# Fourth stream, branch input and layer norm's end on VectorE; low parts and beta on GpSimd

### What does this kernel compute?

```python
# layer 0, on h = einsum('bct,bcd->bdt', x, W[condition])
H_res  = sinkhorn_log(h_norm @ W_res.T + base, num_iters=50, tau=0.1)   # 4x4 for each row
H_pre, H_post = softmax(...), softmax(...)                              # 4 for each row
x_pre  = einsum('btnc,btn->btc', h_streams, H_pre)                      # the branch input
y      = x_pre @ W_branch
x1     = x + einsum('btij,btjc->btic', (1 - g) * I + g * H_res, h_streams) + y * H_post
# layer 1, on x1
s      = relu(x1 @ W1) ** 2 @ down_w + routed(x1)
out    = x1 + (s - mean(s)) * rsqrt(var(s) + eps) * gamma + beta
```

### What does the change do?

VectorE mixes all four streams (20 fused operations for each tile instead of 15), and for each quarter forms the branch input from 32 operations on 128x128, after the softmaxes. The layer norm's end becomes two fused operations on VectorE: (z - mean) * gamma right after the statistics, and z * rstd + x1 once GpSimd has delivered rstd. GpSimd adds beta to x1 right after it has taken the low part of a tile, and no longer does last_stream, branch_input and finish. Semaphores and the waits on them follow.

```diff
 # GpSimd
-            def branch_input(q, par):
-                ...
-            def add_beta(t):
-                pool.tensor_tensor(x1[:, t, :], x1[:, t, :], betab[:, :], ALU.add).then_inc(beta_ok, 1)
-            def finish(n, t):
-                s = t % 4
-                pool.wait_ge(nrm_ok, n + 1)
-                pool.tensor_tensor(z[:, s, :], z[:, s, :], gammab[:, :], ALU.mult).then_inc(fin_step, 1)
-                ...
-                pool.tensor_tensor(x1[:, t, :], x1[:, t, :], z[:, s, :], ALU.add).then_inc(out_ok, 1)
             def low_row(q, t):
                 ...
+                pool.wait_ge(lo_ok, QT * q + t + 1)
+                pool.tensor_tensor(x1[:, t, :], x1[:, t, :], betab[:, :], ALU.add).then_inc(beta_ok, 1)
-            def last_stream(q, t, par, y=None):
-                ...
             def quarter(q, more, prepares):
                 n = QT * q
-                for t in range(GT, QT):
-                    last_stream(q, t, par)
                 inverse_deviation(n, 0)
-                add_beta(0)
-                finish(n, 0)
                 inverse_deviation(n + 1, 1)
                 low_rows(q, 1)
-                ...
-                if more:
-                    branch_input(q + 1, 1 - par)
                 for t in range(2, GT):
                     inverse_deviation(n + t, t)
                 ...
                 inverse_deviation(n + 4, 4)
                 inverse_deviation(n + 5, 5)
-                for t in range(GT):
-                    ahead(t)
-                ...
+                if more:
                     low_rows(q + 1, 0)
                 ...
 # VectorE
+            def branch_input(q, par):
+                dve.wait_ge(smx_ok, q + 1)
+                hold()
+                for n in range(NS):
+                    if n:
+                        dve.wait_ge(xp_st, XP * q + n)
+                    for t in range(QT):
+                        src, c = h[:, par, t, n * P:(n + 1) * P], coef[:, t, 16 + n:17 + n]
+                        if n:
+                            i = v.scalar_tensor_tensor(xpre[:, t, :], src, c, xpre[:, t, :], ALU.mult, ALU.add)
+                        else:
+                            i = v.tensor_scalar(xpre[:, t, :], src, c, None, ALU.mult)
+                    i.then_inc(xp_st if n < NS - 1 else xpre_ok, 1)
             def mixing(q, t, par, y=None):
                 ...
                 for j in range(NS + 1):
-                    for i in range(DS):
+                    for i in range(NS):
                         mixing_step(q, t, par, j, i)
             def iterations_and_mixing(q, c, t, par):
                 ...
                     sink_op(k % 6, slice(0, QT)).then_inc(sk, NG)
-                    if k < MIX:
-                        mixing_step(q, t, par, k // DS, k % DS)
+                    mixing_step(q, t, par, k // NS, k % NS)
+                for k in range(6 * UNROLL, MIX):
+                    mixing_step(q, t, par, k // NS, k % NS)
             def norm(q, t):
                 ...
-                dve.wait_ge(out_ok, n + 1)
                 ...
+                dve.wait_ge(ln_ok, n + 1)
+                hold()
+                v.scalar_tensor_tensor(z[:, t % 4, :], z[:, t % 4, :], mv[:, t % 4, 0:1], gammab[:, :],
+                                       ALU.subtract, ALU.mult).then_inc(ln, 1)
             def normalise(q, t):
-                dve.wait_ge(dev_ok, QT * q + t + 1)
+                n = QT * q + t
+                dve.wait_ge(dev_ok, n + 1)
+                dve.wait_ge(beta_ok, n + 1)
+                dve.wait_ge(ln, 2 * n + 2)
                 hold()
-                v.tensor_scalar(z[:, t % 4, :], z[:, t % 4, :], mv[:, t % 4, 0:1], lnr[:, t % 2, 1:2],
-                                ALU.subtract, ALU.mult).then_inc(nrm_ok, 1)
+                v.scalar_tensor_tensor(x1[:, t, :], z[:, t % 4, :], lnr[:, t % 2, 1:2], x1[:, t, :],
+                                       ALU.mult, ALU.add).then_inc(out_ok, 1)
             def quarter(q, par, more):
                 ...
                 norm(q, 0)
                 if more:
                     softmaxes(q + 1)
+                    branch_input(q + 1, 1 - par)
                 normalise(q, 0)
```

More of the change, by code:

```diff
@@ L187, in adaln_ffn @@
         out_ok = sem("out_ok")
-        fin_step = sem("fin_step")
         dev_step = sem("dev_step")
@@ L219, in adaln_ffn @@
         mix = sem("mix")
-        m3_st, mixed3 = sem("m3_st"), sem("mixed3")
         mixed = sem("mixed")
         ln = sem("ln")
-        dev_ok, nrm_ok = sem("dev_ok"), sem("nrm_ok")
+        dev_ok = sem("dev_ok")
         ln_ok = sem("ln_ok")
-        DS = NS - 1
-        MIX = DS * (NS + 1)
-        M3 = 5
+        MIX = NS * (NS + 1)
         SKA = 5
@@ L260, in adaln_ffn @@
         ABSORB_AT = 1
-        Z = 4
-        POST, SMX, XP, COEF, AB = 11, 2, 6, 3, 3
+        Z = 2
+        POST, SMX, XP, COEF, AB = 11, 2, 3, 3, 3
         block = ctx.enter_context(nc.Block())
@@ L386, in _ @@
             diagonals(1)
-            def branch_input(q, par):
[L390 to L401, removed]
             def inverse_deviation(n, t):
-                if t > GT:
-                    pool.wait_ge(nrm_ok, n - 1)
+                pool.wait_ge(out_ok, Z + n - 1)
                 pool.wait_ge(ln_ok, n + 1)
@@ L410, in inverse_deviation @@
                 pool.tensor_tensor(lnr[:, t % 2, 1:2], lnr[:, t % 2, 0:1], mhalf[:, 0:1], ALU.pow).then_inc(dev_ok, 1)
-            def add_beta(t):
-                pool.tensor_tensor(x1[:, t, :], x1[:, t, :], betab[:, :], ALU.add).then_inc(beta_ok, 1)
-            def finish(n, t):
-                s = t % 4
-                pool.wait_ge(nrm_ok, n + 1)
-                pool.tensor_tensor(z[:, s, :], z[:, s, :], gammab[:, :], ALU.mult).then_inc(fin_step, 1)
-                pool.wait_ge(beta_ok, n + 1)
-                pool.wait_ge(fin_step, n + 1)
-                pool.tensor_tensor(x1[:, t, :], x1[:, t, :], z[:, s, :], ALU.add).then_inc(out_ok, 1)
             for n in range(len(SPLIT)):
@@ L465, in _, with quarter @@
-            branch_input(0, 0)
             inverse_rms(1, 2 * L0T, 0)
             inverse_rms(1, 2 * L0T, 1)
-            for t in range(GT):
[L469 to L472, removed]
             pool.wait_ge(ld_late, 16 * 3)
-            def quarter(q, par, more, prepares):
-                y = RING + YT + LOOPT * q
+            low_rows(0, 0)
+            def quarter(q, more, prepares):
                 n = QT * q
-                def ahead(t):
-                    if more:
-                        last_stream(q + 1, t, 1 - par, y)
-                for t in range(GT, QT):
-                    last_stream(q, t, par)
@@ L485, in quarter @@
                 inverse_deviation(n, 0)
-                add_beta(0)
-                finish(n, 0)
                 inverse_deviation(n + 1, 1)
                 low_rows(q, 1)
-                add_beta(1)
-                finish(n + 1, 1)
-                if more:
-                    branch_input(q + 1, 1 - par)
                 for t in range(2, GT):
                     inverse_deviation(n + t, t)
-                    add_beta(t)
-                    finish(n + t, t)
                 if prepares:
@@ L499, in quarter @@
                     diagonals(q + 2)
-                for t in range(GT, QT):
-                    add_beta(t)
                 inverse_deviation(n + 4, 4)
                 inverse_deviation(n + 5, 5)
-                for t in range(GT):
-                    ahead(t)
-                    if more and not prepares and t:
-                        low_row(q + 1, t - 1)
-                if prepares:
+                if more:
                     low_rows(q + 1, 0)
-                elif more:
-                    low_row(q + 1, GT - 1)
@@ L515, in quarter @@
                 inverse_deviation(n + 6, 6)
-                finish(n + 4, 4)
                 inverse_deviation(n + 7, 7)
-                for t in range(GT + 1, QT):
-                    finish(n + t, t)
             with pool.Fori(0, NQ - 2) as q:
-                quarter(q, q % 2, True, True)
-            quarter(NQ - 2, (NQ - 2) % 2, True, False)
-            quarter(NQ - 1, (NQ - 1) % 2, False, False)
+                quarter(q, True, True)
+            quarter(NQ - 2, True, False)
+            quarter(NQ - 1, False, False)
         @block.tensor
@@ L809, in high_row @@
                 act.wait_ge(mixed, QT * q + t + 1)
-                act.wait_ge(mixed3, QT * q + t + 1)
                 s = slice(t % GT * P, t % GT * P + P)
@@ L928, in hold @@
             def hold():
-                spot[0] += 1
+                spot[0] = 1 + spot[0] % 79
                 return v.memset(held[:, spot[0]:spot[0] + 1], 0.0)
@@ L1065, in softmaxes @@
             def softmaxes(q):
-                if not isinstance(q, int) or q:
-                    dve.wait_ge(mixed3, QT * q)
                 dve.wait_ge(sk_act, SKA * q + 1)
@@ L1104, in mixing_step @@
                 if j:
```

(17 more changed lines are left out.)

### What does the profiler show before the change?

The page is one execution under the profiler, slowest core; times in us unless marked ns, Lnnn a source line. Parts: engine busy times, 40 slices in busy tenths (PEclk is TensorE's granted clock), DMA queues, the critical chain, the costliest instruction groups (busy, mean ns, idle before and its releaser), DMA issues.

```text
span 866.8 us, 14272 instructions
## 1 busy us (share of the span) xinstructions
PE 755.6 (87%) x3066; PEld 521.2 (60%) x3066; DVE 703.0 (81%) x3157; ACT 246.5 (28%) x468; POOL 424.7 (49%) x546
## 2 busy tenths in 40 slices
PE   5888989028999999869999999699999879999993
PEld 3763457027757857557568585585686438657751
DVE  7899999999997999889979998799979996812013
ACT  2251336013313425323133163220332023223300
POOL 3123364267049707591298055932890459457005
PEclk9998989557999999979998999889989969999998
DMA  8211041000030200030221000300010002001001
GB/s 249 92 42 57 0 152 67 0 0 1 2 110 26 62 2 2 0 98 0 63 71 61 1 0 0 99 1 12 27 57 6 1 1 99 0 13 37 0 1 48
DMA packets 20201, 33.81 MB, mean 39 GB/s; under 512 B 3976, under 2 KB 5128, under 8 KB 20128
## 3 DMA queue, kind: packets, MB, share of 16 engines
q1 hardware_dynamic: 20128, 33.06, 11.7%
HBM read 24.66 MB, written 8.39 MB: 38 GB/s over the span
## 4 chain that ended last, share of the span: by engine, by line
PE 42%; DVE 35%; issue 16%; POOL 2%; DVEq 2%; ACT 1%; DMA 0%; POOLq 0%; ACTq 0%
PE sb L529 16%; PE ub L529 15%; DVE x L1109 9%; PE rb L529 9%; DVE uv L1138 5%; DVE red L1137 4%; DVE uv L1133 3%; DVE red L1131 3%; DVE kt L1129 2%; PE tb L529 2%; DVEq L1145 2%; DVE kt L1135 1%; DVE bst L1215 1%; DVE z L1213 1%; DVE lz L1083 1%
## 5 line engine op out<-in xcount | busy, mean ns | idle before, releaser
L529 PE MATMUL sb<-dn,rT 128*128 128x512 f32 x512 | 234.3, 604 | 0.0
L1109 DVE SCALAR_TENSOR_TENSOR x<-h,coef,x 128x128 f32<-128x128 f32 x384 | 164.9, 474 | 5.5 <-issue 4.8
L358 POOL TENSOR_TENSOR held<-none 128x1 f32<-128x1 f32 x84 | 20.8, 248 | 297.7 <-DVE mv L1218 230.2
L529 PEld LDWEIGHTS sb<-dn,rT 128*128 128x128 f32 x512 | 96.8, 192 | 101.1 <-issue 98.6
L529 PE MATMUL ub<-x1T_hi,w_hi 128*128 128x512 f32 x256 | 79.0, 434 | 19.3 <-ACT rT L883 13.5
L1137 DVE TENSOR_REDUCE red<-kt 128x16 f32<-128x64 f32 (+1 forms) x356 | 82.3, 267 | 2.5 <-DVE red L1137 0.9
L883 ACT ACTIVATE rT<-ub 128x512 f32<-128x512 f32 x64 | 38.2, 597 | 137.7 <-PE ub L529 137.6
L1213 DVE TENSOR_TENSOR z<-sb,rts 128x512 f32<-128x512 f32 x32 | 21.5, 671 | 67.8 <-issue 44.5
L529 PE MATMUL ub<-x1T_hi,w_lo 128*128 128x512 f32 x256 | 75.7, 421 | 0.0
L529 PE MATMUL ub<-plus,x1T_lo 128*128 128x128 f32 x128 | 30.2, 364 | 50.2 <-ACT x1T_lo L756 26.1
L529 PE MATMUL ub<-x1T_lo,w_hi 128*128 128x512 f32 x256 | 73.1, 410 | 0.0
(11 more groups left out here) (194 smaller groups left out, 1418.7 us busy)
## 6 DMA issues: line engine op xcount, KB each, us to landing
xin<-in_x_dram SPq DMA_DIRECT2D x32, 256.0 KB, 4.4
x<-in_x_dram SPq DMA_DIRECT2D x32, 256.0 KB, 2.7
out_dram<-x SPq DMA_DIRECT2D x32, 256.0 KB, 2.0
dn<-in_L_ffn_up_w_dram SPq DMA_DIRECT2D x1, 2048.0 KB, 10.2
dn<-in_L_ffn_down_w_dram SPq DMA_DIRECT2D x1, 2048.0 KB, 10.0
h<-in_L_cond_weight_dram SPq DMA_DIRECT2D x1, 1024.0 KB, 9.4
z<-in_L_ffn_fc_w_dram SPq DMA_DIRECT2D x2, 512.0 KB, 8.2
rT<-in_L_cond_weights_dram SPq DMA_DIRECT2D x4, 64.0 KB, 4.9
```

The costliest lines, as they stand in the source:

```text
L529: return nc.tensor.matmul(o, lhsT=l, rhs=r, start=start, stop=stop)
L1109: v.scalar_tensor_tensor(xs, src, c, xs, ALU.mult, ALU.add).then_inc(mix, 1)
```

### What were the times without the change?

| | before |
|---|---|
| median of the runs | 870.4 us |
| the profiled execution, its time | 868.55 us |
| the profiled execution, its span | 866.8 us |
| granted TensorE clock, mean | 0.918 |
| PE busy | 755.6 us (87%) |
| DVE busy | 703.0 us (81%), 3157 instructions |
| POOL busy | 424.7 us (49%), 546 instructions |
| ACT busy | 246.5 us (28%) |
| mixing on DVE, 128x128 from h, 384 operations (L1109) | 164.9 us, mean 474 ns |
| normalise on DVE, 128x512, 32 operations (L1226) | 29.6 us, mean 926 ns |
| the chain that ended last | PE 42%, DVE 35%, issue 16%, POOL 2% |

### Faster or slower?

Change in run time: +2.7%.

The changed kernel takes 894.5 us (median of four runs, 891.4 to 896.5) against 871.35 for the kernel before: ratio 1.0269, 95% interval 1.0219 to 1.0318. It is slower by 23 us, where 18 us less was forecast. The profiled execution took 891.4 us, with a span of 889.6.

The account below looks back on a forecast made before the run. VectorE's path bounds the quarter, TensorE's 168 us close below; after the change TensorE holds it. Two quarters 7 us less each, third 1 less, before the loop 2 more, end 5 less: 18 less, 852 us, range 838 to 865.

Parts of the forecast that it names:

- mixing is slow because GpSimd works beside it: Four tiles mixed ahead: without GpSimd's fourth stream in SBUF, 80 operations at 0.27 us take 21.6 us, where 60 take 28.
- the branch input's size: VectorE's added work per quarter: 32 branch-input operations at 0.27 us, 8.6 us of about 18 us added.
- its waits have room for it: VectorE's waits per quarter, 5.7 us for the absorb step and 5.4 for late deviations, can take its added busy time.
- the quarter held at 170 us by TensorE: Loop quarters: the period falls from about 177 to about 170 us, TensorE's limit; 7 us less in each of two.
- some 9 us: Per quarter, VectorE's other operations beside a busy GpSimd shrink by this much, estimated by the ratio 1.48 against 0.54 us.
- The new pass with gamma: Layer norms on VectorE: eight more passes over 128x512 per quarter at the present normalise's 0.54 us, 4.3 us added.
- VectorE's busy time: Per quarter, from 158.8 us, it rises by only about 3 us after added work and faster operations.
- Ahead of the loop: Before the loop, the branch input costs 8 us and faster mixing returns 6: 2 us more.
- The third quarter: This quarter has no such slack as the two loop quarters: 1 us less.
- The end: At the kernel's end, three tiles no longer pass through GpSimd: 5 us less.
- The other side as the prediction named it: Mixing stays slow: 72 new operations cost 0.47 us, VectorE passes 177 us, kernel about 890; slower overall had chance 0.10.

### Why was the prediction wrong?

**The main cause.** The branch input, 32 operations that GpSimd did beside VectorE at little cost, became 8.6 us of VectorE's own time in every quarter, and most of that stood where nothing hides it. With the branch input alone put back on GpSimd the kernel took 876.2 us instead of 894.5: 18 of the 23 us. With 21 of its 32 operations left out and nothing moved it took 871.95. The second cause is GpSimd's queue: beta between the low parts put the deviation of a quarter's seventh tile behind 14 us of work, and VectorE waited 9.2 us for it. With beta added later as well as the branch input back, the kernel took 863.0 us, 13 less again, and 0.7% less than the kernel before (869.9 us beside these runs). Undoing both is worth 31 us, more than the 23 lost: the rest of the change gains 7 to 8, with faster mixing among it.

TensorE's clock doesn't make the loss by itself. Its mean granted clock was 0.918 before and 0.905 after; with beta alone added later it was 0.917, and the kernel still took 887.7 us.

**Right: mixing is slow because GpSimd works beside it.** The prediction put the mixing of four tiles ahead at 21.6 us for 80 operations, where 60 had taken 28. It took 22.3 (530.4 to 552.7 us, in a loop quarter). VectorE's timeline after, one tile; 16 operations at the pace of 0.27 us:

```profile
535.88 4.29 DVE L1034 SCALAR_TENSOR_TENSOR x<-h,coef,x 128x128 f32<-128x128 f32 x16
540.09 1.14 DVE L1034 SCALAR_TENSOR_TENSOR x<-ybr,coef,x 128x128 f32<-128x128 f32 x4
```

The Trainium skill, "SBUF — State Buffer", section "Who interferes with whom", states that a VectorE instruction with two SBUF inputs contends with a GpSimd instruction that reads SBUF, and one with at most one SBUF input, outside the two-port modes, does not. The runs agree on both: the mixing operation, two inputs in SBUF, went from 474 to 358 ns when GpSimd did less; the Sinkhorn products, one of their two inputs in PSUM, took 232 ns in the changed kernel and 231 with the branch input back on GpSimd.

**Right: the branch input's size.** 8.6 us were forecast for a quarter and 8.6 measured. What was missed is that moving the fourth stream and moving the branch input are unequal. GpSimd's fourth stream ran beside mixing and slowed it: in the kernel before, twelve operations took 6.97 us, with GpSimd busy for 6.7 of them, instead of 3.24. Taking it over costs VectorE five operations for each tile, 1.35 us. GpSimd's branch input ran beside Sinkhorn operations that it doesn't slow: taking it over costs 8.6 us, and with it back on GpSimd the time up to the routing fell by 4.9.

**Wrong, the step that failed: "its waits have room for it".** The prediction counted VectorE's waits of a quarter, 5.7 us in the absorb step (in the middle of the Sinkhorn iterations, where VectorE waits for ScalarE) and 5.4 us for deviations, as room for the added work. Only the first was, and it was too small: it fell to 0.3, and ScalarE now waited 6.0 us for VectorE. The second grew from 5.4 to 10.3, since the change also lengthened the queue ahead of the deviation, which the prediction didn't read in the new order of GpSimd's program. So the routing of the second group, behind the absorb step, came 106.6 us after the quarter's first operation instead of 103.5, and TensorE waited 2.9 us for it. That wait alone isn't the loss: it was 4.3 us in the fastest kernel, with the branch input back on GpSimd and beta later.

**Wrong: the quarter held at 170 us by TensorE.** The prediction took TensorE's 168 us of work as a floor that VectorE's time slides under. But the two hand over to each other: the last norm needs TensorE's last product, and TensorE's next products wait behind VectorE's first coefficient operations. The pause at that point was 6.8 us in one loop quarter of the kernel before and 8.9 after. Nor did TensorE's work stay at its size: it was busy 175.6 us instead of 170.4 in the first loop quarter and 170.3 instead of 167.9 in the second, at granted clocks of 0.94 instead of 0.97 and 0.92 instead of 0.94. With 21 of the 32 branch-input operations left out, and TensorE's program untouched, its busy time over the span fell from 764.5 to 757.0 us (755.6 before), so most of that follows from VectorE's work. The two loop quarters became 10.2 and 8.0 us longer instead of 7 shorter.

**Wrong in size.** Of the "some 9 us" that other operations would gain from a quieter GpSimd, the last fused operation on 128x512 gained nothing: 935 ns, where normalise took 926. Beside low parts and beta it took 1.4 to 1.75 us, elsewhere 0.75. The new pass with gamma took 824 ns on average instead of 540. VectorE's busy time rose by 6.6 us in the quarter (158.7 to 165.3), where 3 were forecast. Ahead of the loop the loss was 7.1 us instead of 2: the branch input cost its 8, but the 80 mixing operations took 28 us there, as the 60 had, because low parts and beta run beside three of the four tiles. The third quarter lost 4.6 us up to its last coefficients instead of gaining 1.

**The end: near in number.** From the last coefficients to the end the time fell by 7.1 us; 5 were forecast, for tiles that no longer pass through GpSimd. Not all of the 7.1 is that: with most of the branch input left out and the same end, it fell by 3.2 only, so part of it seems to be VectorE coming later to the start of that stretch.

**The other side as the prediction named it** was about 890 us by mixing that stays slow. The time came near it by luck: mixing did get faster, 358 ns an operation instead of 474.

### What carries over to other kernels?

Before moving work off a helper engine, ask of each piece what it costs the main engine where it runs now: work beside operations that don't contend with it costs little, and taking it over costs its full length. Waits of the main engine are room only for work that stands ahead of them, and only if the change doesn't lengthen what is waited for; so read the helper's new program order too, since one small result behind a long queue can hold a whole handover. Two engines that are both about 90% busy may still wait for each other once a period, and then any delay of either lengthens the period.

### What did the runs show of the hardware?

VectorE's mixing and GpSimd's work on SBUF slow each other, and in these rows one of the two lost. In the changed kernel's timeline ahead of the loop, 16 mixing operations take 6.39 us with two GpSimd operations beside them; in a loop quarter, where GpSimd is idle, they take 4.29 us:

```profile
195.73 6.39 DVE L1034 SCALAR_TENSOR_TENSOR x<-h,coef,x 128x128 f32<-128x128 f32 x16
...
196.45 1.28 POOL L400 TENSOR_TENSOR x1T_hi<-x,x1T_lo 128x512 fp32r<-128x512 f32 x1 [4.95 <-ACT x1T_lo L669]
...
197.81 1.27 POOL L403 TENSOR_TENSOR x<-x,betab 128x512 f32<-128x512 f32 x1
```

Here VectorE loses 2.1 us to 2.55 us of GpSimd's work, and GpSimd nothing. Elsewhere GpSimd loses: its low part at 549.69 us took 3.99 us beside mixing, against 1.28 above, and the 16 mixing operations that it starts beside still took 4.29:

```profile
547.21 4.29 DVE L1034 SCALAR_TENSOR_TENSOR x<-h,coef,x 128x128 f32<-128x128 f32 x16
```

How much is lost depends on the operations: beside the smaller operations of GpSimd's fourth stream, in the kernel before, twelve mixing operations lost 3.7 us (6.97 instead of 3.24) while GpSimd was busy for 6.7.
